# A transformer block with window attention on eight cores: two inverse roots move to ScalarE, the mask to its queue, and the order of all steps is written anew

**Profile.** How to read it: one execution, slowest core, us unless ns; L and a number is a source line. 1 busy time by engine, 2 the same in 40 slices (tenths; PEclk the granted TensorE clock), 3 DMA queues, 4 the chain that set the end, 5 groups by cost and what they waited for, 6 DMA issues and landing times. The chain is left out here.

```text
span 1036.7 us, 30330 instructions; the slowest of 8 cores (1028.4 to 1036.7 us)
## 1 busy us (share of the span) xinstructions
PE 920.9 (89%) x10011; PEld 607.6 (59%) x10011; DVE 825.5 (80%) x3344; ACT 752.6 (73%) x1526; POOL 645.6 (62%) x1102
## 2 busy tenths in 40 slices
PE   5757887988789999899889999898999999999998
PEld 2536776767646666565555666666556665554444
DVE  5457798899989888987887888998888987677551
ACT  1325585767788878798777888777887888967764
POOL 2696756567676567665755767675665665467432
PEclk9768998889899999999899999999999999999999
DMA  8100000000012101111011111110120012113221
GB/s 178 19 1 9 10 6 5 6 10 6 5 38 73 41 11 37 41 42 41 9 38 37 46 38 45 42 32 16 42 71 20 24 33 68 40 38 107 70 74 41
DMA packets 30854, 39.12 MB, mean 38 GB/s; under 512 B 7336, under 2 KB 30082, under 8 KB 30436
## 3 DMA queue, kind: packets, MB, share of 16 engines
q1 hardware_dynamic: 30700, 37.19, 13.5%
HBM read 33.49 MB, written 3.69 MB: 36 GB/s over the span
## 5 line engine op out<-in xcount | busy, mean ns | idle before, releaser
L1817 ACT ACTIVATE ht<-ps,packed 128x392 f32<-128x392 f32 x512 | 268.2, 591 | 38.6 <-PE ps L1099 28.1
L1109 PE MATMUL ps<-ht,we 128*64 128x392 f32 x1024 | 195.8, 506 | 2.6 <-ACT ht L1817 0.8
L1099 PE MATMUL ps<-xs,we_hi 128*128 128x392 f16 x512 | 170.1, 332 | 3.7 <-DVE tt L1337 1.3
L1099 PE MATMUL ps<-xs,we_lo 128*128 128x392 f16 x512 | 169.1, 330 | 0.0
L1565 POOL TENSOR_TENSOR sc<-sc,mx 113x392 f32<-113x392 f32 x128 | 109.1, 869 | 49.9 <-DVE mx L1285 49.4
L1464 DVE SCALAR_TENSOR_TENSOR yg<-ps,packed,gb 128x392 f32<-128x392 f32 x128 | 77.4, 618 | 42.9 <-PE ps L1109 29.8
L1109 PEld LDWEIGHTS ps<-ht,we 128*64 128x64 f32 x1024 | 64.1, 136 | 77.4 <-issue 61.2
L1537 POOL TENSOR_TENSOR rs<-ve,cs 98x4 f32<-98x4 f32 x96 | 99.4, 1035 | 14.0 <-DVE z L1256 1.1
L1654 ACT ACT_TABLE_LOAD x72 | 92.4, 1283 | 11.0 <-DMA packed<-in_wts 8.3
L1099 PEld LDWEIGHTS ps<-xs,we_hi 128*128 128x128 f16 x512 | 51.0, 100 | 55.6 <-ACT ht L1817 13.5
L952 PE MATMUL ps<-cs,pr 113*98 113x113 f32 x512 | 71.5, 285 | 11.0 <-DVE sc L1280 4.4
(11 more groups left out here) (205 smaller groups left out, 2262.9 us busy)
## 6 DMA issues: line engine op xcount, KB each, us to landing
gb<-gates SPq DMA_DIRECT2D x128, 196.0 KB, 3.7
out_y<-yo SPq DMA_DIRECT2D x32, 98.0 KB
xg<-in_x SPq DMA_DIRECT2D x29, 98.0 KB
bias<-in_rel SPq DMA_DIRECT2D x1, 1200.5 KB, 12.8
bias<-in_w SPq DMA_DIRECT2D x2, 512.0 KB
packed<-in_wts SPq DMA_DIRECT2D x1, 871.5 KB, 7.0
gb<-in_amask SPq DMA_DIRECT2D x2, 300.1 KB
we<-in_w SPq DMA_DIRECT2D x1, 512.0 KB
```

The lines of the kernel that those rows point to most:

```text
L1099: last = pe.matmul(bank(f"in{b}", g)[:, 0:GTOK], we1[half][:, 128 * b:128 * (b + 1)], xs[:, g.j % 2, :], start=(half == 0), stop=(half == 1))
L1109: last = pe.matmul(bank(f"out{p}", g)[C * e:C * (e + 1), 0:GTOK], we2[:, b, :], ht[:, b % 8, :], start=(h == 0), stop=(h == 1), skip_group ...
L1817: act.activation(ht[:, b % 8, :], bank(f"in{b}", g)[:, 0:GTOK], ACT.Gelu, bias=be1[:, b:b + 1], scale=1.0 / WSCALE).then_inc(S["h_ready"], 1)
```

**Starting point.**

| | before |
|---|---|
| three executions | 1041.68, 1045.55, 1110.63 us |
| median | 1045.55 us |
| the profiled execution: its time / span of its slowest core | 1038.48 us / 1036.7 us |
| spans of the 8 cores | 1028.4 to 1036.7 us |
| mean granted TensorE clock of the cores | 0.954 to 0.964 |
| busy: PE, DVE, ACT, POOL | 920.9, 825.5, 752.6, 645.6 us |
| PE instructions | 10011 |
| DMA moved | 39.12 MB, mean 38 GB/s |

**Reference program.**

```python
# stage 1: window attention (49 tokens, 8 heads) and an MLP
y = ln1(x); win = windows(roll(y, -3))
q, k, v = split(win @ qkv_w.T + qkv_b)
attn = softmax(q * scale @ k.T + rpb_table[rel_index] + attn_mask)
x = x + unroll(attn @ v @ proj_w.T + proj_b)            # x1
h = gelu(ln2(x) @ fc1_w.T + fc1_b)                      # hidden 256
h = (h - mean(h)) * rsqrt(var(h) + 1e-5) * ln3_w + ln3_b    # normalisation "3"
x = x + (h @ fc2_w.T + fc2_b)                           # t
# stage 2: linear attention over a whole image
u = (t - mean(t)) * rsqrt(var(t) + 1e-5)                # normalisation "u"
k, v = layernorm(k(u)), layernorm(v(u)); kv = k.T @ v / tokens of the image
t = t + gelu((q(u) @ kv + u) @ W_proj.T + b_proj) + u
# stage 3: router over 8 experts of which 2 are taken, normalisation "x"
xn = (t - mean(t)) * rsqrt(var(t) + 1e-5)
h = gelu(xn*g_e + b_e @ W1_e + b1_e) for every expert e
out = t + sum(weight_e * (h @ W2_e + b2_e))
```

**Patch.** Four things are done. The mask's two DMAs are issued from ScalarE's queue at its start, and no longer from SyncE's queue behind the other loads. The roots of the normalisations "3" and "u" leave GpSimd: ScalarE computes ln(var + eps) and then exp(-0.5 * that), in steps `l3 e3 lu eu`, which need the Exp and Ln table. All hours are new, with the first steps (`hot`, `csum`, `eoff` on TensorE) in another order. The places and numbers of the unused products are new as well: 174 before and 234 after.

```diff
 FRONT = dict(
-    act="""... ge0 ge1 hnt0 hnt1 uh uts sq sl sd sn sr""",
-    pool="""w1lo bi0 bi1 r1 pw1 mm1 zl keB sub0 sub1 sub2 sub3 r2 pw2 x1b r3 pw3 ru pwu tu""",
+    act="""... ge0 ge1 hnt0 hnt1 l3 e3 lu eu uh uts sq sl sd sn sr""",
+    pool="""w1lo bi0 bi1 r1 pw1 mm1 zl keB sub0 sub1 sub2 sub3 r2 pw2 x1b tu""",
...
 TIMETABLE = """
-    csum: 1604
-    hot: 1916
-    eoff: 2714
...
+    hot: 1961
+    csum: 2759
...
+    eoff: 2887
...
+    exp: 5892 7519 8560 9867 11734 13163 15211 16977 18410 19846 22283 24219 27369 31170 34725 36501 38744 42258 44006
...
+    ge1: 9128 10648 12231 14395 15998 17460 19404 21227 21666 23800 25662 30270 32643 35885 38250 41430 44703 46365
...
+    l3: 9787 11685 13305 14838 16656 18260 19759 21973 22022 24360 26137 30786 33276 36452 38695 42140 45336 46749
...
+    e3: 9825 11723 13343 14876 16694 18298 19797 22011 22060 24398 26176 30825 33314 36490 38734 42178 45374 46787
...
+    lu: 10207 11951 13850 15162 16928 18857 20187 22234 23377 26219 27320 33227 34567 38646 40123 42423 46547 47218
...
+    eu: 10245 11989 13888 15200 16966 18923 20317 22272 23415 26257 27358 33265 34605 38684 40293 42473 46585 47307
...
+    sl: 12937 13518 15352 16705 18074 20158 22071 23435 24746 30636 30836 34395 35439 40142 42189 43681 47377 49480
...
 AWAKE = """
-    G: 6x17
-    comb: 31x17
-    k: 0x6 1x6 5x6 6x6
-    s00: 5x8 10x9 12x7
-    z2T: 0x8 8x1
...
+    G: 4x9 6x9
+    comb: 23x20 31x17
+    k: 0x13 2x6
+    onT: 0x3 1x10 3x5 5x14
+    z2T: 1x16 5x6 8x11
...
@@ block.sync
             sp.dma_start(brb[:, :], brow.partition_broadcast(TOK)).then_inc(experts_in, 16)
-            sp.wait_ge(cleared, 1)
-            for w in range(2):
-                sp.dma_start(mask_sb[w * C:w * C + WA, 0:TILES * WA].rearrange("q (p k) -> q p k", k=WA),
-                             amask.rearrange("(p w) q k -> w q p k", w=2)[w]).then_inc(mask_in, 16)
@@ block.gpsimd
-            for L in "123ux":
+            for L in "12x":
                 steps[f"r{L}"] = lambda g, L=L: rstd(g, L)
                 steps[f"pw{L}"] = lambda g, L=L: power(g, L)
@@ block.scalar
+            act.wait_ge(cleared, 1)
+            for w in range(2):
+                act.dma_start(mask_sb[w * C:w * C + WA, 0:TILES * WA].rearrange("q (p k) -> q p k", k=WA),
+                             amask.rearrange("(p w) q k -> w q p k", w=2)[w]).then_inc(mask_in, 16)
             act.wait_ge(weights_in, 32)
...
+            def root_log(g, L):
+                now(act, f"rstd_{L}", g, -2)
+                now(act, f"meanvar_{L}", g)
+                tables("exp and ln")
+                act.activation(ve[L][:, g.j % 2, :], mv[L][:, g.j % 2, :, 1], ACT.Ln, bias=k("eps")[0:TOK, 0:1]).then_inc(S[f"vareps_{L}"], 1)
+
+            def root_exp(g, L):
+                now(act, {"1": "z_ready", "2": "z2_ready", "3": "t_ready", "u": "u_ready", "x": "x_scale"}[L], g, -2)
+                now(act, f"vareps_{L}", g)
+                tables("exp and ln")
+                act.activation(rs[L][:, g.j % 2, :], ve[L][:, g.j % 2, :], ACT.Exp, scale=-0.5).then_inc(S[f"rstd_{L}"], 1)
```

More of the change, by code:

```diff
@@ L68 @@
            u ul kvss kvn Gs mixd0 mixd1 mixd2 mixd3""",
-    act="""pos1 w1hi zh zt qs kt exp pt0 pt1 pt2 pt3 os ot z2h z2t ge0 ge1 hnt0 hnt1 uh uts sq sl sd sn sr""",
-    pool="""w1lo bi0 bi1 r1 pw1 mm1 zl keB sub0 sub1 sub2 sub3 r2 pw2 x1b r3 pw3 ru pwu tu""",
+    act="""pos1 w1hi zh zt qs kt exp pt0 pt1 pt2 pt3 os ot z2h z2t ge0 ge1 hnt0 hnt1 l3 e3 lu eu uh uts sq sl sd sn sr""",
+    pool="""w1lo bi0 bi1 r1 pw1 mm1 zl keB sub0 sub1 sub2 sub3 r2 pw2 x1b tu""",
     sp="""pos ld""",
@@ L114 @@
[L114 to L125, removed]
@@ new lines @@
+    q: 3854 4298 4551 5285 10262 10943 12677 13836 15740 17851 19076 20674 22910 25678 31431 34329 35354 38115 41543
+        44364 47216 49747 52481 55444 58322 60810 63431 66168 67993 71533 75206 75975
+    s0: 3947 4854 7082 7989 10514 11573 13045 15407 16981 18450 19786 22010 23585 26313 32401 34602 36492 38670 42201
+        45089 47372 50928 52880 55972 59011 61004 63782 66486 69026 73096 75645 77596
+    s1: 4073 6835 7743 8507 10673 11652 14267 15857 17271 18549 19922 22134 24327 30446 33232 34801 37632 40714 43252
+        45992 49285 51630 52960 56052 59091 61084 63862 66695 69476 73572 76024 77959
@@ new lines @@
+    pT0: 6116 7684 8725 10032 12074 13337 15583 17142 18819 20010 22513 25035 28966 32481 34890 37089 40522 43640
+        46607 49234 51442 53194 55634 58466 61390 63460 66314 69106 71453 75732 77748 79446
+    pT1: 6197 7845 8768 10322 12156 13466 15626 17379 18949 20140 22556 25306 29155 32616 35140 37169 40569 43702
+        46650 49442 51851 53572 55677 58508 61433 63553 66357 69149 72770 75775 77790 79509
+    o0: 6283 7825 8854 10167 12314 13567 16176 17622 19242 20525 22841 25752 30352 32942 35120 37298 40694 43922 46878
+        49422 52024 53323 56703 58657 61956 64088 66600 69578 73400 75955 77936 79638
@@ new lines @@
+    pT2: 6361 7889 8808 10363 12233 13603 15667 17484 18989 20180 22633 25383 29196 32657 35181 37210 40651 43742
+        46690 49482 51898 53667 55718 58549 61473 63593 66398 69190 72863 75816 77831 79550
+    o1: 6442 8069 8967 10484 12379 13667 16392 17664 19262 20545 23018 25854 30372 32962 35401 37387 41061 43942 46972
+        49629 52044 54085 56723 58677 61976 64108 67079 69598 73983 76364 78240 80022
+    pT3: 6528 7931 9010 10617 12334 13707 16131 17527 19118 20404 22755 25707 29962 32721 35309 37252 40796 43785
+        46898 49782 51979 53748 55760 58592 61516 63636 66441 69232 72906 75890 77877 79592
@@ new lines @@
+    o2: 6614 8090 8987 10594 12400 13793 16413 17685 19283 20566 23039 25875 30392 32983 35422 37408 41082 43963 46992
+        49827 52072 54106 56880 58720 62122 64129 67211 69619 74004 76385 78261 80043
+    o3: 6696 8113 9241 10760 12473 13891 16436 17708 19306 20589 23062 25898 30415 33006 35445 37601 41105 43986 47026
+        49925 52110 54128 56903 58803 62145 64152 67234 69642 74027 76408 78284 80066
+    oT: 6991 8224 9507 10894 12625 14440 16547 18104 19517 20703 23173 26092 30603 33184 35560 37714 41232 44211 47245
+        50100 52350 54266 57322 58963 62399 64263 67618 70933 74138 76543 78457 80481
@@ new lines @@
+    onT: 7295 8459 9881 11344 12982 15360 16752 18401 20053 21643 23767 28082 31028 33753 35845 38144 41571 44412
+        47508 51202 53237 54782 57675 59599 62624 64507 67808 71271 75235 77205 78969 81106
+    proj: 7418 8589 10187 11466 13151 15487 17185 18630 20328 21779 24051 28507 31301 34109 36417 38273 41694 44534
+        47631 51328 53360 55030 58102 59814 62819 64652 68272 71562 75491 77345 79152 81236
+    z2T: 8664 9846 11734 14013 14835 16718 18530 20751 21156 23271 25116 29943 32238 35273 37849 41021 43622 45952
+        48954 52140 54820 56436 59795 62103 64798 66566 70371 72504 76814 78385 80729 82414
@@ new lines @@
+    hT1: 9201 10854 12585 14488 16071 17781 19477 21316 21739 23944 25814 30693 33426 35959 38348 41503 44777 46529
+        49699 52551 55515 56803 60539 62584 65329 68347 70789 73420 77305 78875 81186 82968
+    fc2: 9362 11020 12816 14623 16197 17959 19603 21452 21865 24162 25947 31138 33558 36272 38525 42056 44944 46733
+        49956 52735 55805 56934 60860 63223 65715 68781 70981 73763 77431 79227 81313 83112
+    uT: 11846 12960 14802 16111 17353 19748 21253 23092 24307 28041 28838 33538 35100 39156 41001 42912 46951 48383
+        50741 54372 57623 58637 63368 65038 66799 70465 72484 75935 78812 80675 82583 84360
@@ new lines @@
+    kv: 12423 13226 15044 16342 17572 19872 21401 23221 24473 28457 29893 33703 35223 39341 41136 43057 47065 48758
+        51045 54839 57730 58744 63502 65165 66944 70580 72627 76106 78919 80782 82715 84484
+    G: 13282 14212 15939 17060 18325 20449 22458 23691 25202 30882 31376 34725 35999 40428 43002 44113 49367 50249
+        53139 56203 58834 60484 64452 66640 69308 73459 73709 76591 79812 81994 84007 85466
+    mixp0: 23825 44259 66776 85595
+    mixp1: 23905 44345 66925 85763
+    mixp2: 24015 45168 67001 85853
@@ new lines @@
+    mixp3: 24126 45278 67175 85961
+    lp: 24409 24524 24562 24962 25640 26241 35476 38387 45478 45834 46568 51403 54334 57919 60053 63039 67334 67373
+        69363 73534 74186 75273 79408 83547 86135 86174 86357 86396 86447 86485 86524 86857
+    xnT: 26292 28062 28653 31007 34582 37431 38426 43334 47452 48972 51240 54314 57431 60464 62176 65695 69558 70390
+        73514 76004 77576 79489 80982 84774 87338 88066 88540 89092 91459 93107 93301 94157
+    logit: 26423 28264 28820 31283 35383 37820 38750 43683 47595 49611 51789 55426 57644 60791 62662 65860 69673 70497
+        73654 76231 78187 79675 81783 85110 87444 88194 89282 89956 91980 93282 93929 95221
@@ new lines @@
+    comb: 29310 30528 32766 35025 38768 41391 44038 47141 49850 53842 56258 58888 61735 64816 67100 69402 71882 73908
+        76156 79879 82604 84680 85520 87261 89881 90759 91906 93137 94647 95920 97282 98136
+    sua: 810
```

(160 more changed lines are left out.)

548 lines of the change are left out of this document (186 added, 362 removed).

**Effect.** Run time stayed within half a per cent, up by 0.48%.

The changed kernel takes 1048.65 us (median of 14 executions, 1044.21 to 1099.72) against 1045.03 us for the kernel before in the same session (14 executions). The ratio is 1.0048 with a 95% interval from 1.0026 to 1.0071: slower by half a per cent. All medians here are over all executions, while a ratio leaves out those in which one die ran at a lower clock and took longer.

The account below looks back on a forecast made before the run. The prediction took TensorE to bound the kernel nearly everywhere, though fed badly early on. It summed 1045 - 8 (early stretches) - 3 (mask and first steps) + 5 (steady part) = 1039 us, range 1018 to 1060 us.

Parts of the forecast that it names:

- TensorE bounds the kernel, GpSimd has slack, so moving its roots wins little: From 600 to 900 us TensorE is busy 282.30 of 300 us, GpSimd 191.29; the 80 us taken from GpSimd bound nothing there.
- About 80 table loads, ScalarE at about 790 us, GpSimd at about 566 us: Whole kernel: some 80 table loads where 72 were, about 10 us more; ScalarE from 753 to about 790 us, GpSimd about 566.
- The early stretches give back 8 us, the mask and first steps 3 us: Between 75 and 300 us lighter GpSimd, new order and unused products return 8 us; earlier mask and first steps at most 3.
- 5 us lost in the steady part, because a root may wait for a run of gelus: In the steady part ScalarE, at 83%, gets 4% more work and a root may wait for gelus: 5 us lost.
- the counter-case: ScalarE's roots behind table switches delay TensorE 0.8 us in each of 32 groups: 1066 us; slower by over 2% given 0.15.

**Why the prediction failed.**

The prediction was 1039 us, 6 us faster than before; measured were 1048.65 us against 1045.03, 3.6 us slower. The main cause of the outcome is the new order of the steps. With the two roots left out of both kernels, so that neither GpSimd nor ScalarE computes them, the new order took 1048.92 us and the old one 1038.58 us, 0.95% apart by their ratios to the kernel before. These two kernels differ in their unused products and in the mask's queue as well, but neither is the loss: with the products taken out of both full kernels the changed one was 1.7% slower, and with the mask back in its old queue it was no faster (1.0064 against 1.0048). No run had the new order and nothing else. The roots' move itself changed next to nothing beside that. Point by point:

- **"TensorE bounds the kernel, GpSimd has slack, so moving its roots wins little": right.** In the old order VectorE waited 4.2 us in all for these roots (2.9 and 1.3 us), and leaving them out altogether took the kernel before from a ratio of 1 to 0.9979 (0.9955 to 1.0003), 1038.58 us against 1041.61.
- **"About 80 table loads, ScalarE at about 790 us, GpSimd at about 566 us": right.** 80 loads, 786.8 us and 569.1 us were measured. The Trainium skill, page "ScalarE activation tables: per-element evaluation and per-set limits", section "What a function is on this engine", says that two functions in different sets are one table load of 1283 ns apart and two in one set need none. The trace agrees with its 1283 ns, and the roots show the second half: 64 of them cost 8 loads, since they stand next to other Exp and Ln steps.
- **"The early stretches give back 8 us, the mask and first steps 3 us": a sum not far off, by luck, from two terms that were wrong.** On TensorE's rows the changed kernel was 8.1 us ahead when TensorE had done 250 of its 863 us of useful work (products whose result is used, counted at full clock), where 11 were forecast. But it had first fallen 5.0 us behind, where 3 us of gain were put down for the mask and the first steps, and then won 13.1 us, where 8 were put down. Of these 13.1 us about half came with the unused products: from 100 to 300 us the granted clock (mean of the cores) rose from 0.91 to 0.96, with all unused products taken out of both kernels it was 0.86 and 0.85, and 6.8 us of the gain were left, mostly less idle time. The lighter GpSimd gave 2 us at most: with the two roots left out of the old order the clock stayed at 0.91 and the kernel was 2 us ahead at the same point. The mask's new place gave nothing. Issuing the mask's two loads held ScalarE for 21.55 us and put off its first table load; it cost little, because the next step in ScalarE's list waited even longer, for VectorE. With the mask back in SyncE's queue the ratio was 1.0064 (1.0031 to 1.0097), not apart from 1.0048. The Trainium skill, page "DMA: Bandwidth & Descriptors", section "Issuing engines are not separate DMA queues", says that DMAs started on several engines save only the time it takes to start them, and that this is usually small relative to the DMA itself. That nothing was gained agrees with the first half. The second half does not hold here, and the measurement decides: the issue took 21.55 us, and the mask's packets ran from 7.2 to 28.6 us, about as long.
- **"5 us lost in the steady part, because a root may wait for a run of gelus": the step that failed, in size and in cause.** In the profiled executions 18 us were lost after 250 us of useful work, from 8.1 us ahead to 9.9 us behind. ScalarE's roots have no share in it that the times show: VectorE waited 0.9 us for them (0.7 and 0.2), and without them the new order was as slow, 1.0074 (1.0040 to 1.0108) against 1.0048, with 14 us lost after the same point. I had priced the change by what its two moved steps do and had taken the rewritten order as neutral. The same order with the roots back on GpSimd took 1080.84 us, ratio 1.0361, and VectorE's waits for the two roots were 12.4 us (10.0 and 2.4) where they are 0.9: the new order leaves little time between a root and its user, which a short root on ScalarE meets and one on GpSimd does not.
- **"ScalarE becomes the engine that TensorE waits for in every group, 1066 us" (the counter-case): didn't happen.** (32 times 0.8 us on top of the sum of 1039 would be 1065 us.) ScalarE was busy 252.07 of 300 us from 600 us on and VectorE's waits for the roots fell from 4.2 to 0.9 us.

In the sum: leaving the roots out of the old order was worth about 2 us (0.2%), at the edge of what the measurement tells; the new order costs about 10 us with its unused products in place (1048.92 - 1038.58). Without unused products on either side the whole change is 1.7% slower by the ratios (1066.83 and 1050.24 us), so the new placement of products, with 67 more of them, buys back much of what the order loses. What in the order does it stays open, also because the hours fix the choice of PSUM banks along with the order, and no run took the two apart. The traces place the loss: 10 us between 250 and 500 us of useful work, split between idle time (18.8 to 23.4 us) and the half clock (1.8 to 7.4 us), and 8 us between 700 and 800, where TensorE idles 4.2 us more and runs 2.5 us of unused products more. No single wait carries it: from 300 to 900 us TensorE got two new waits of 3.9 us (for the sum of the linear attention, which VectorE forms) and 3.5 us (for the transposed probabilities, which ScalarE copies) and lost 3 us each of two others.

**What to carry to other kernels.**

Where every engine's list is rewritten along with a small change, the rewrite is the change: price the moved steps by who waits for them today (here 4.2 us), and then give the order an uncertainty of its own, here 10 us in 1045. Leaving the moved steps out of both kernels, which gives wrong values but a time, tells the two apart in one pair of runs. Idle time of TensorE that is filled with unused products is not a loss to be removed before a run without them has been timed: here they were worth 0.8% and 2.0%.

**What the runs showed of the hardware.**

- Issuing two strided DMAs (0.61 MB in packets of 196 bytes, queue 10) from ScalarE's queue held that engine's instruction stream from 2.17 to 23.72 us; from SyncE's queue, behind other loads, the second of the same pair took 13.1 us in the kernel before (core 0). It is a cost of the issuing engine, to be put where nothing is waiting. Here ScalarE's next step waited for VectorE anyway.
- A root as Ln and Exp on ScalarE took 296 + 202 ns on 98 x 4 numbers, an addition and a power on GpSimd 211 + 1035 ns.
- Taking out 167 unused products of 128 x 256 lowered the granted clock between 100 and 300 us from 0.91 to 0.85 (mean of the cores); taking out 234 in another order of the same useful work lowered it from 0.96 to 0.86. Taking 24 us of work from GpSimd in that stretch left it at 0.91.
